# Preparing queries and keys of an attention and FFN layer: other homes, order and norms

## The edit

- WQ has a home for each of its four pairs, with a semaphore for each piece of 512 KB. The loads are queued in the order WKU (its first quarter), WQ 0, the rest of WKU, WKV, WQ 1, x block 0, WQ 2 and 3, x block 1.
- x lands in the slot of its own second part: sixteen slots, and VectorE overwrites x there in place.
- Key block 0 and two pairs of queries stand between the AT pairs 0, 1 and the AT pairs 2, 3.
- Queries take three banks of PSUM in turn, and the transposes of AT go to the banks in which AT was.
- One norm matmul a pair: a mask gives the sums of the two heads on the two halves of the partitions, in one bank of 512 columns. Maxima are written in bf16, one column per pair, and a small matmul with `sel` spreads them over the partitions.
- The transposed keys are evacuated per block, behind the first pair of queries, instead of in two halves at the end.
- The bias is computed in two parts: block 0 in the last block of the loop, blocks 1 to 3 after the first scores.
- WO 0 is loaded after WVU, which waits for the last query matmul, as before.

The diff, without declarations of semaphores, the constants on GpSimd and the programs' unchanged parts:

```diff
+    qmx = at("qmx", [128, 16], BF16, 3040)
...
-    WQ = at("WQ", [128, 2, 4, D], F32, 3584)
-    AT = at("AT", [128, 4, D], F32, 36352)
-    WKU = at("WKU", [128, 16, 128], F32, 52736)
+    WQ = at("WQ", [128, 4, 4, D], F32, 3584)
+    AT = at("AT", [128, 4, D], F32, 77312)
+    WKU = at("WKU", [128, 16, 128], F32, 93696)
...
-    XM = at("XM", [128, 12, 2, 512], F32R, 134656)
-    XR = at("XR", [128, 4, 2, 512], F32, 183808)
+    XM = at("XM", [128, 16, 2, 512], F32R, 134656)
+    XR = at("XR", [128, 16, 2, 512], F32, 134656)
...
-    KTD = at("KTD", [128, 512], F32, 134656)
+    KTD = at("KTD", [128, 256], F32, 204288)
...
-        return (tb * DC + c) % 12
+        return (tb * DC + c) % 16
+
+    nr_order = [("k", 0), ("q", 0), ("q", 1), ("q", 2)]
+    for i in range(1, 4):
+        nr_order += [("k", i)] + [("q", 4 * i - 1 + j) for j in range(4)]
+    nr_order.insert(nr_order.index(("q", 12)) + 1, ("b", 0))
+    nr_order += [("q", 15), ("b", 1)]
+    nr = {x: i for i, x in enumerate(nr_order)}
+
+    def nr_bank(x):
+        return S[0][:, 0:512] if nr[x] < nr["k", 3] else PY[:]
...
         def load_wq(p):
             for j in range(4):
-                e.dma_start(out=WQ[:, p % 2, j, :], in_=wq[p, :, j, :]).then_inc(s_wq[p % 2], 16)
-
-        def load_x(k):
-            tb, j = divmod(k, 4)
-            ge(e, v_xq, 2 * (k - 4) + 2)
-            e.dma_start(out=XR[:, k % 4, :, :], in_=xT[tb, :, 2 * j:2 * j + 2, :]).then_inc(s_x[k % 4], 16)
-
+                e.dma_start(out=WQ[:, p, j, :], in_=wq[p, :, j, :]).then_inc(s_wq[p][j], 16)
+
+        def load_x(tb):
+            ge(e, pe_q, 4 * (tb - 1))
+            for j in range(4):
+                k = 4 * tb + j
+                s = xslot(tb, 2 * j)
+                e.dma_start(out=XR[:, s:s + 2, 1, :], in_=xT[tb, :, 2 * j:2 * j + 2, :]).then_inc(s_x[k % 8], 16)
+
+        e.dma_start(out=WKU[:, 0:4, :], in_=wku[:, 0:4, :]).then_inc(s_c0, 16)
         load_wq(0)
+        e.dma_start(out=WKU[:, 4:16, :], in_=wku[:, 4:16, :]).then_inc(s_wku, 16)
+        e.dma_start(out=WKV[:], in_=wkv).then_inc(s_wkv, 16)
         load_wq(1)
+        load_x(0)
+        load_wq(2)
+        load_wq(3)
+        load_x(1)
         e.dma_start(out=b1s[:], in_=b1c).then_inc(s_c1, 16)
         e.dma_start(out=sclc[:], in_=bass.AP(tensor=scl.tensor, offset=scl.offset,
                                              ap=[[0, 128], [1, 1]])).then_inc(s_c1, 16)
-        e.wait_ge(pe_at, 1)
-        load_wq(2)
-        for k in range(4):
-            load_x(k)
-        e.wait_ge(pe_at, 2)
-        load_wq(3)
-        for k in range(4, 16):
-            load_x(k)
+        load_x(2)
+        load_x(3)
 
         e.wait_ge(pe_q, 16)
-        e.wait_ge(pe_kt, 4)
+        e.wait_ge(v_kt, 8)
         e.dma_start(out=WVU[:], in_=wvu).then_inc(s_wvu, 16)
 
         def load_wo(p):
-            if p == 0:
-                e.wait_ge(v_xq, 32)
-            else:
-                e.wait_ge(pe_bt, 2 * p)
+            ge(e, pe_bt, 2 * p)
...
     def tensor_program(e):
         def at_pair(p):
-            e.wait_ge(s_wq[p % 2], 64 * (p // 2 + 1))
             if p == 0:
-                e.wait_ge(s_c0, 32)
-            ge(e, a_at, p - 1)
-            for half in range(2):
-                for j in range(4):
+                e.wait_ge(s_c0, 16)
+            if p == 1:
+                e.wait_ge(s_wku, 16)
+            if p >= 2:
+                e.wait_ge(v_av, 2 * (p - 1))
+            for j in range(4):
+                e.wait_ge(s_wq[p][j], 16)
+                for half in range(2):
                     mm = e.matmul(S[p % 2][:, half * 512:(half + 1) * 512], WKU[:, 4 * p + j, :],
-                                  WQ[:, p % 2, j, half * 512:(half + 1) * 512], start=(j == 0), stop=(j == 3))
+                                  WQ[:, p, j, half * 512:(half + 1) * 512], start=(j == 0), stop=(j == 3))
             mm.then_inc(pe_at)
 
         def tr_pair(p):
@@ -396,11 +407,10 @@
             if p == 0:
                 e.wait_ge(g_idn, 2)
             for half in range(2):
-                b = 2 * p + half
-                ge(e, v_av, b - 1)
                 for j in range(4):
                     c = 4 * half + j
-                    mm = e.transpose(PU[b % 2][:, j * 128:(j + 1) * 128], AT[:, p, c * 128:(c + 1) * 128], idn[:])
+                    o = half * 512 + j * 128
+                    mm = e.transpose(S[p % 2][:, o:o + 128], AT[:, p, c * 128:(c + 1) * 128], idn[:])
                 mm.then_inc(pe_tr)
...
         def kn_kt(tb):
             e.wait_ge(a_sqk, tb + 1)
             if tb == 0:
-                e.wait_ge(g_c, 6)
-            ge(e, v_km, tb)
-            e.matmul(PU[2][:], masks[64:128, 1, :], SQK[64:128, tb % 2, :], start=True, stop=True).then_inc(pe_kn)
+                e.wait_ge(g_c, 5)
+                e.wait_ge(v_av, 8)
+            if tb == 3:
+                e.wait_ge(v_kst, 4)
+                e.wait_ge(a_kvs, 4)
+            ge(e, v_nr, nr["k", tb])
+            e.matmul(nr_bank(("k", tb)), masks[64:128, 1, :], SQK[64:128, tb % 2, :],
+                     start=True, stop=True).then_inc(pe_nr)
...
         def q(tb, p):
             n = 4 * tb + p
-            if n < 2:
-                e.wait_ge(v_av, 8)
+            if n < 3:
+                e.wait_ge(v_av, 2 * p + 2)
             else:
-                e.wait_ge(v_qq, 2 * (n - 1))
-                e.wait_ge(a_sqq, n - 1)
+                if n == 3:
+                    e.wait_ge(v_av, 8)
+                e.wait_ge(v_qq, 2 * (n - 2))
+                e.wait_ge(a_sqq, n - 2)
             for c in range(DC):
                 s = xslot(tb, c)
-                e.matmul(PU[n % 2][:], AM[:, 0, c, p * 128:(p + 1) * 128], XM[:, s, 0, :],
+                e.matmul(PU[n % 3][:], AM[:, 0, c, p * 128:(p + 1) * 128], XM[:, s, 0, :],
                          start=(c == 0), stop=False)
-                mm = e.matmul(PU[n % 2][:], AM[:, 1, c, p * 128:(p + 1) * 128], XM[:, s, 1, :],
+                mm = e.matmul(PU[n % 3][:], AM[:, 1, c, p * 128:(p + 1) * 128], XM[:, s, 1, :],
                               start=False, stop=(c == DC - 1))
             mm.then_inc(pe_q)
 
         def qn(n):
             e.wait_ge(a_sqq, n + 1)
-            ge(e, v_qm, n)
-            e.matmul(S[0][:, 0:512], masks[:, 0, :], SQ[:, n % 2, :], start=True, stop=True)
-            e.matmul(S[0][:, 512:1024], masks[:, 1, :], SQ[:, n % 2, :], start=True, stop=True).then_inc(pe_qn)
+            ge(e, v_nr, nr["q", n])
+            e.matmul(nr_bank(("q", n)), masks[:, 0, :], SQ[:, n % 2, :], start=True, stop=True).then_inc(pe_nr)
+
+        def spread_qmax(i):
+            e.wait_ge(v_nr, nr["b", i])
+            if i == 0:
+                e.wait_ge(g_c, 8)
+            cols = slice(0, 4) if i == 0 else slice(4, 16)
+            k = 4 if i == 0 else 12
+            e.matmul(PY[:, 0:k], sel[:, 0, :], qmx[:, cols], start=True, stop=True)
+            e.matmul(PY[:, k:2 * k], sel[:, 1, :], qmx[:, cols], start=True, stop=True).then_inc(pe_nr)
 
         at_pair(0)
         at_pair(1)
         tr_pair(0)
+        tr_pair(1)
+        kv(0)
+        q(0, 0)
+        q(0, 1)
         at_pair(2)
-        tr_pair(1)
         at_pair(3)
         tr_pair(2)
         tr_pair(3)
-        for tb in range(NQB):
+        kn_kt(0)
+        q(0, 2)
+        qn(0)
+        q(0, 3)
+        qn(1)
+        qn(2)
+        for tb in range(1, NQB):
             kv(tb)
             for p in range(4):
                 q(tb, p)
                 if p == 0:
                     kn_kt(tb)
-                n = 4 * tb + p
-                if n > 0:
-                    qn(n - 1)
-        qn(15)
+                qn(4 * tb + p - 1)
+                if tb == 3 and p == 1:
+                    spread_qmax(0)
 
         def scores(n):
             qi, h, kk = n // 64, (n // 8) % 8, n % 8
             if n == 0:
-                e.wait_ge(v_qm, 16)
+                e.wait_ge(v_nr, nr["q", 10] + 1)
                 e.wait_ge(v_kst, 4)
                 e.wait_ge(a_kst, 4)
-                e.wait_ge(v_qq, 32)
+                e.wait_ge(v_qq, 8)
             if n == 1:
-                e.wait_ge(v_kt, 4)
-                e.wait_ge(a_kt, 2)
+                e.wait_ge(v_kt, 8)
...
+                e.wait_ge(v_qq, 32)
+                e.wait_ge(a_sqq, 16)
...
         scores(0)
+        qn(15)
         scores(1)
+        spread_qmax(1)
...
         def xq(tb, c):
-            i = tb * DC + c
-            e.wait_ge(a_xa, i + 1)
+            e.wait_ge(a_xa, tb * DC + c + 1)
             s = xslot(tb, c)
-            stt_q(XM[:, s, 1, :], XM[:, s, 0, :], XR[:, (i // 2) % 4, i % 2, :]).then_inc(v_xq)
+            stt_q(XM[:, s, 1, :], XM[:, s, 0, :], XR[:, s, 1, :]).then_inc(v_xq)
 
         def kst_v(tb):
             e.wait_ge(a_sqk, tb + 1)
@@ -691,67 +726,89 @@
             stt_v(KST[64:128, ts], PY[0:64, :], KST[0:64, ts]).then_inc(v_kst)
 
         def km(tb):
-            e.wait_ge(pe_kn, tb + 1)
```

(236 more changed lines are left out.)

15 lines of the change are left out of this document (5 added, 10 removed).

## The computation

```python
# per sequence: T = 2048 tokens, D_MODEL = 1024, 8 heads of 256, KV_LRANK = 64
q = x @ Wq.T                                  # per head
kv_latent = x @ Wkv_down.T                    # 2048 x 64, shared by the heads
k = kv_latent @ Wk_up.T
v = kv_latent @ Wv_up.T
attn = softmax(q @ k.T * HEAD_DIM ** -0.5)    # per head
x = layernorm(x + concat(attn @ v) @ Wo.T)
h = x @ W1.T + scale * einsum('bsd,bhd->bsh', x, m1) + b1   # m1, m2: products of tokens of x
x = layernorm(x + gelu(h) @ W2.T + scale * einsum('bsh,boh->bso', h, m2) + b2)
```

## Where the time went without the edit

| | before |
|---|---|
| time, median of 3 | 1833.96 us (1831.67 to 1961.54) |
| profiled execution, span of the slowest core (1) | 1829.8 us; the cores 1803.1 to 1829.8 |
| TensorE, VectorE, ScalarE busy | 87%, 67%, 44% |
| first AT matmul starts | 16.9 us |
| first key matmul (`kv(0)`) starts | 67.8 us |
| key matmuls of block 1 start | 97.7 us |
| last query evacuation on ScalarE starts | 174.0 us |
| first exponentials: ET, EU | 184.6 us, 185.6 us |
| DMA by slices of 5 us from 0 on | 126, 264, 290, 244, 180, 40, 271, 258, 324, 319, 46 GB/s |

### Its profile

The page is one execution under the profiler, slowest core; times in us unless marked ns, Lnnn a source line. Parts: engine busy times, 40 slices in busy tenths (PEclk is TensorE's granted clock), DMA queues, the critical chain, the costliest instruction groups (busy, mean ns, idle before and its releaser), DMA issues.

```text
span 1829.8 us, 22192 instructions; the slowest of 8 cores (1803.1 to 1829.8 us)
## 1 busy us (share of the span) xinstructions
PE 1587.1 (87%) x6556; PEld 1219.0 (67%) x6556; DVE 1234.8 (67%) x2036; ACT 813.2 (44%) x950; POOL 61.1 (3%) x100
## 2 busy tenths in 40 slices
PE   5787999966998988665999999998769999999995
PEld 2454666744665765444788888887657888888874
DVE  0456778975998998354667666675846766677646
ACT  1444878875989888221322333223321233222320
POOL 1000000020000000011000000000110000000000
PEclk9898899997999999888999999999989999999997
DMA  7321222035011022349332233323496234332202
GB/s 222 105 70 45 72 67 90 13 61 57 7 55 57 13 99 65 113 138 203 102 86 86 84 93 91 84 80 121 129 225 142 74 86 103 81 86 84 68 24 92
DMA packets 75395, 163.43 MB, mean 89 GB/s; under 512 B 13424, under 2 KB 29808, under 8 KB 75024
## 3 DMA queue, kind: packets, MB, share of 16 engines
q1 hardware_dynamic: 64400, 124.24, 25.3%
q0 software_dynamic: 10880, 37.77, 7.6%
HBM read 145.06 MB, written 16.92 MB: 89 GB/s over the span
## 4 chain that ended last, share of the span: by engine, by line
PE 66%; DMA 12%; DVE 7%; ACT 7%; issue 5%; POOL 1%; SPq 1%; DVEq 0%; ACTq 0%; POOLq 0%
PE S L593 22%; PE P L614 11%; PE P L616 11%; PE S L488 4%; PE P L506 4%; PE P L508 3%; DMA ACC<-b2r 3%; ACT ET L1109 3%; DMA ACC<-z1d 3%; DVE EV L765 2%; ACT EU L1115 2%; DMA WQ<-wq 2%; PE P L537 2%; PE P L519 2%; PE P L539 1%
## 5 line engine op out<-in xcount | busy, mean ns | idle before, releaser
L593 PE MATMUL S<-ZM,W1M 128*128 128x512 f32 x2048 | 476.9, 394 | 31.8 <-DVE W1M L672 20.8
L593 PEld LDWEIGHTS S<-ZM,W1M 128*128 128x128 f32 x2048 | 390.2, 191 | 116.1 <-issue 34.2
L614 PE MATMUL P<-W2M,HM 128*128 128x512 f32 x1024 | 408.2, 399 | 47.0 <-DVE HM L669 29.3
L616 PE MATMUL P<-W2M,HM 128*128 128x512 f32 x1024 | 405.2, 396 | 0.0
L765 DVE TENSOR_TENSOR EV<-ET,EU 128x1024 fp32r<-128x1024 f32 x256 | 307.2, 1220 | 16.0 <-ACT EU L1115 4.3
L1109 ACT ACTIVATE ET<-S,nbias 128x1024 f32<-128x1024 f32 x256 | 282.6, 1114 | 33.8 <-PE S L488 24.9
L614 PEld LDWEIGHTS P<-W2M,HM 128*128 128x128 f32 x1024 | 196.8, 192 | 94.3 <-issue 53.5
L506 PE MATMUL P<-EU,KVT 128*128 128x512 f32 x512 | 209.9, 410 | 53.3 <-DVE EV L765 51.5
L1032 ACT ACTIVATE W2M<-W2R 128x512 fp32r<-128x512 f32 x128 | 75.0, 626 | 379.6 <-PE P L616 339.9
L888 DVE TENSOR_TENSOR ACC<-P,ACC 128x512 f32<-128x512 f32 x256 | 173.4, 686 | 91.2 <-PE P L616 67.1
L616 PEld LDWEIGHTS P<-W2M,HM 128*128 128x128 f32 x1024 | 196.6, 192 | 40.6
(11 more groups left out here) (109 smaller groups left out, 1223.1 us busy)
## 6 DMA issues: line engine op xcount, KB each, us to landing
W1R<-w SPq DMA_DIRECT2D x64, 512.0 KB, 3.6
W2R<-w SPq DMA_DIRECT2D x128, 256.0 KB, 3.4
WQ<-wq SPq DMA_DIRECT2D x16, 512.0 KB, 13.1
XR<-xT SPq DMA_DIRECT2D x16, 512.0 KB, 5.6
WO<-wo SPq DMA_DIRECT2D x16, 512.0 KB, 8.4
XT<-xtok SPq DMA_DIRECT2D x16, 512.0 KB, 7.6
z1d<-XT POOLq DMA_DIRECT2D x16, 512.0 KB, 3.4
E<-evd SPq DMA_DIRECT2D x64, 128.0 KB, 3.7
```

Of the source, the lines that this page charges most:

```text
L593: mm = e.matmul(ps[:, half * 512:(half + 1) * 512], W1M[m % 2][:, k, c, :], ZM[:, half, c, k, :], start=(c == 0 and k == 0), stop=(c == DC ...
L614: e.matmul(ps[:], HM[:, hs, 0, t * 128:(t + 1) * 128], W2M[tau % 2][:, k, 0, :], start=(k == 0), stop=False)
L616: mm = e.matmul(ps[:], HM[:, hs, 1, t * 128:(t + 1) * 128], W2M[tau % 2][:, k, 1, :], start=False, stop=(k == 3))
```

## Measured

Run time went up by 0.74%.

The changed kernel took 1854.29 us (median of 20; the kernel before on the same chips 1843.37). The ratio is 1.0074, 95% interval 1.0045 to 1.0103: slower by some 13.6 us, where 1799 us for the 1834 of then, a gain of 1.9%, had been forecast. The profiled execution took 1850.41 us, its slowest core (core 2) a span of 1848.6 us. The ratios go by executions in which neither die ran at a lowered granted clock; there were none in the last two of the six experiments, where one die was lowered behind the preparation only, so that the slowest of cores 0 to 3, on the other die, stands in for their time.

The account below looks back on a forecast made before the run. The change was taken to act only before attention, where TensorE ends the preparation, partly by waiting. Gains of 23 us (loads), 5 (loop) and 7 (tail) sum to 35: 1834 - 35 = 1799 us, range 1786 to 1813.

Parts of the forecast that it names:

- the loads: Loading before attention: homes for all WQ pairs keep the queue moving; keys of block 1 start near 74 us, gaining 23 us.
- the loop over the blocks: Preparation loop of 110.2 us: sixteen norm matmuls go and each maximum halves from 1223 ns, gaining 5 us.
- the tail ahead of attention: From last query evacuation to first exponential: 11.6 us falls to about 4.5 by per-block key evacuation and early bias, gaining 7.
- the 14.6 us of waits: TensorE's waits for the maxima of the norms before attention; most stay, behind x splits on VectorE and one norm bank.
- The third query bank buys little: In the preparation loop, a third PSUM bank for queries gains little, as no wait on those banks showed; no separate size.
- The way to the other side: Before attention: x waits behind WQ, norm bank and VectorE's order stretch the loop beyond the loads' saving; about 1838 us.

Follow-up runs that it names:

- the last two of the six experiments: Changed kernel with x block 1 split early, 1842.5 us; the same plus a separate bank for the keys' norms, 1825.7 us; kernel before 1832.5 (slowest of cores 0 to 3).

## Looking back

### Why the prediction was wrong

A gain of 35 us had been forecast, of 23 us by the loads, 5 by the loop over the blocks and 7 by the tail ahead of attention. The kernel became some 13.6 us slower.

**Main cause.** The change puts the norms of the keys and of the queries into one PSUM bank. So in each of blocks 1 to 3 TensorE stops at the next queries' norm until VectorE has taken the key maximum, which stands in VectorE's program behind the evacuation of the pair just computed: waits of 4.23, 3.91 and 4.14 us (core 2), each with a stretch at the 1.2 GHz level behind it. With the keys' norms of blocks 0 to 2 in the idle second bank of the pair (in block 3 the keys' norm stays in the new bank and the queries' norm behind it goes to the old one), attention's first VectorE step came at 175.6 us instead of 196.4, and the kernel took 0.9991 of the time of the one before instead of 1.0074. That one bank is worth 20.8 us at the start of attention, more than the whole loss of 10.8 us there.

**"The loop gains 5 us, since 16 matmuls go and the maxima halve; most of the 14.6 us of waits stays."** This is the step that failed. The savings are there (a maximum took 693 ns, before 1223), but from the keys of block 1 to those of block 3 the changed kernel took 66.7 us, the kernel before 54.9. With the keys' norms in a bank of their own it took 51.1 us: 3.8 us of gain were there in these two blocks, and the shared bank cost 15.6. I counted one bank for the norms as something that stays. It was so for the queries; the keys' norms had a bank of their own, and sharing made a wait that no row of before could show. The sharing stands in the diff: each norm waits for all maxima ahead of it in one list, keys' and queries'.

**The clock left out.** Every term was summed at full clock. With 18 useless matmuls in each of the three waits, attention began 6.5 us sooner (189.9 us instead of 196.4), and the granted clock behind a wait was 1.00 instead of 0.52. A wait of 4 us thus cost some 6 us on the mean.

**"The loads gain 23 us: the keys of block 1 start near 74 us instead of 97.7."** The early start was there, and most of it was lost again before block 1. The keys of block 0 did start 29.2 us earlier, and the wait for WQ fell by half. But block 1 started at 86.8 us. One part is a misreading: 97.7 us was the moment at which its matmuls went on after a wait for x; they had begun at 93.5 us on that core (92.1 on the mean of the cores), so that the same count gave some 19 us. The other is what the count left out: TensorE waited 2.94 and 5.60 us (core 2) for maxima of block 0 that stood behind four x splits each, and 2.01 us for AM, behind which the granted clock was 0.54 for 3.7 us. The 64 matmuls of AT did not lose it: 33.6 us on core 2, before 34.3 on core 1. With the splits of x done in the idle stretch before, block 1 started at 82.0 us, 3.2 us sooner when counted from the keys of block 0. With the loads alone in the kernel before, attention began 3.0 us earlier and the time did not change (1.0013 [0.9985, 1.0041]).

**"The tail gains 7 us."** It did not. From the keys of block 3 to VectorE's first step of attention the changed kernel took 42.9 us, before 38.6. The early first bias has a wait of its own, 4.2 us at the matmul that spreads the maxima; moving this matmul back by one pair brought attention forward by 4.0 us, and the stretch to 38.0 us. With the keys' norms in a bank of their own and the early bias kept it was 37.8 us. Either one takes back the loss, and neither gives the 7 us. And VectorE has a last evacuation, two maxima and the second bias to do once the first exponential has started: its first step came 5.2 us after that start (193.0 and 198.2 us, core 2), before 2.2 us (184.6 and 186.8 us, core 1).

**"The third query bank buys little."** Not tried alone. The kernel with the loads alone has two banks and kept the old pace of the loop, so nothing speaks against it.

**The way to the other side** that the prediction named, a blocking norm bank and VectorE's order stretching the loop by more than the loads save, is what happened, with a loss of some 13.6 us for the 4 named. Its other half, x held up behind WQ, did not: ScalarE went on to x block 0 at 35.5 us without a wait (core 2). The wrong step was to leave this way out of the sum without following one norm, its maximum and the next norm through the three programs.

**What stays open.** Attention's start moved by +10.8 us with the change, by -10.0 with the keys' norms in their own bank, by -3.0 with the loads alone, by +6.8 with the later bias and by +4.3 with the filler matmuls. The ratios, at 1832 to 1843 us, say +13.6, -1.6, +2.4, +14.3 and +6.0 us. So 2 to 8 us more are lost after that start in each, in code that the change hardly touches; the interval of a ratio is 4 to 5 us either way, but all five point the same way. From the first EV to the end the profiled execution took 1631.6 us before and 1641.5 with the change (means of the eight cores). Of these 9.9 us, 2.4 lie up to the last EV and 7.5 behind it. But behind the last EV cores 0 to 3 took 1103.8 us before and 1102.2 with the change, and cores 4 to 7 1089.8 and 1106.4, so one execution of each does not show that the change is the cause.

### What to carry to other kernels

When two streams of results are put into one buffer, follow one round of it through every engine's program: the reader that frees the buffer may stand behind work that waits for the engine you want to keep busy. A wait of TensorE costs more than its length where the clock falls in it or behind it, so sum the half-clock stretch too. An input that lands early gains only as much as the first in-order engine that must treat it is told to do so early.

### What the runs showed of the hardware that was not expected

The granted clock can fall after a wait is over. On core 2 it was 1.00 through the wait of block 1 and for 1 us behind it, then 0.52 for 3.4 us while TensorE was fully busy, then 1.00 again. In block 2 it fell in the last microsecond of the wait (at 134.0 us; the wait ended at 134.83) and stayed at 0.50 until 140.8 us, and in block 3 it fell at 171.5 us, 0.3 us before the wait ended. The length of a wait alone did not decide it: behind one of 2.95 us the clock stayed at 1.00 (matmuls from 114.9 us on), behind one of 2.23 us it was 0.51 from 123.7 to 126.9 us. Matmuls whose results nobody reads kept it at 1.00 and brought attention forward (first EV 196.4 to 189.9 us). At the half clock matmuls of 512 columns start every 0.43 us, at full clock every 0.23 us.
